# Batch norms in one chain per feature half, other fillers between phases, and recurrent weights loaded in eight pieces

## The edit

- Start: fewer filler products (6, 6 and 3 instead of 12, 9 and 6). VectorE folds the degree's addition and subtraction into one operation, copies the degree row earlier, makes the scaled inverse root once, and forms both parts of `ahath` from PSUM; TensorE no longer waits for operations behind them.
- The recurrent weights come in eight loads of 256 KB between the loads of x, instead of two loads of 1 MB ahead of chunk 4.
- The first batch norm is one chain for each half, with the last chunk's statistics of the second half inside the first chain. The products of the second layer take the first half of chunks 0 and 1 first. Two operations of the affine part are one.
- The bias operands and the graph weights' low parts are made between chunks 3 and 20 of the second layer, instead of ahead of it.
- At the end of the second layer the last statistics come ahead of the last copy, and the last two low weights behind the batch norm. TensorE's fillers (15 instead of 17, with another operand) no longer stand behind the wait for all low weights; that wait is at the first product that reads them.

```diff
--- before.py
+++ after.py
@@ -50,7 +50,10 @@
-WARM_LOAD, WARM_DEGREES, WARM_AHAT, WARM_NORM1, WARM_NORM2 = 12, 9, 6, 27, 17
+WARM_LOAD, WARM_DEGREES, WARM_AHAT, WARM_NORM1, WARM_NORM2 = 6, 6, 3, 22, 15
+LSTM_PIECES = 8
+BN_STEPS = 6
+FIRST_HALVES = ((0, 0), (1, 0), (0, 1), (1, 1))
 BANK_GATE = "igfo"
@@ -298,7 +303,7 @@
...
         early = cell["y"][:, :, :].rearrange("p a (q c) -> p (a q) c", c=P)
-        adj_n, bgr, ahat = early[:, 0, :], early[:, 4:6, :], early[:, 6, :]
+        adj_n, bgr = early[:, 0, :], early[:, 4:6, :]
         ahath = early[:, 1, :].bitcast(F16).rearrange("p (l c) -> p l c", l=2)
...
@@ -487,11 +492,16 @@
...
                 sp.dma_start(dst, src).then_inc(ld_misc, 16)
-            sp.dma_start(wst[:, 0, :], WihT).then_inc(ld_lstm, 16)
-            sp.dma_start(wst[:, 1, :], WhhT).then_inc(ld_lstm, 16)
+
+            def load_lstm(i):
+                src, at = (WihT, WhhT)[i % 2], slice(i // 2 * CH, (i // 2 + 1) * CH)
+                sp.dma_start(wst[:, i % 2, at], src[:, at]).then_inc(ld_lstm, 16)
+
             for k in range(UNROLL, CHUNKS):
...
                 sp.dma_start(x_ring[:, k % UNROLL, :], xn[:, cols(k)]).then_inc(ld_x[k % UNROLL], 16)
+                if 6 <= k < 6 + 3 * LSTM_PIECES and k % 3 == 0:
+                    load_lstm(k // 3 - 2)
...
@@ -533,10 +543,10 @@
...
             keep_warm(ones, ones, WARM_DEGREES)
-            pe.wait_ge(pre_d, 6)
+            pe.wait_ge(pre_d, 7)
             pe.transpose(ps[:, 0, 0:P], tmp[:, 1, :], ident).then_inc(pre_t, 1)
             keep_warm(ones, ones, WARM_AHAT)
-            pe.wait_ge(pre_d, 9)
+            pe.wait_ge(pre_d, 10)
...
@@ -577,17 +587,24 @@
...
             pe.wait_ge(z_cp, CHUNKS)
-            for k in range(CHUNKS):
+
+            def layer2(k, h, n):
+
+                pe.wait_ge(r_act, n)
+                return mm(ps[:, k % UNROLL, :], w2[:, h, :], z[:, h, cols(k)], h == 0, h == HALVES - 1)
+
+            for n, (k, h) in enumerate(FIRST_HALVES):
+                last = layer2(k, h, n + 1)
+                if h == HALVES - 1:
+                    last.then_inc(o_mm, 1)
+            for k in range(2, CHUNKS):
                 if k >= UNROLL:
                     pe.wait_ge(o_cp, k - (UNROLL - 1))
-                for h in range(HALVES):
-                    pe.wait_ge(r_act, k * HALVES + (h + 1))
-                    last = mm(ps[:, k % UNROLL, :], w2[:, h, :], z[:, h, cols(k)], h == 0, h == HALVES - 1)
-                last.then_inc(o_mm, 1)
-
-
-            pe.wait_ge(w_lo, CHUNKS)
-            keep_warm(W[:, 0, 0, 0:P], W[:, 0, 0, 0:CH], WARM_NORM2)
+                layer2(k, 0, k * HALVES + 1)
+                layer2(k, 1, k * HALVES + 2).then_inc(o_mm, 1)
+
+
+            keep_warm(bias1_w[:], bias1_x[:, :, :].rearrange("p b c -> p (b c)"), WARM_NORM2)
             pe.wait_ge(o_cp, CHUNKS)
...
@@ -600,6 +617,8 @@
...
                 if u.p == 1:
+                    if u.k == 0 and g == 0:
+                        pe.wait_ge(w_lo, CHUNKS)
                     pe.wait_ge(h0l_d, chunk_no(g, u.c))
...
@@ -654,7 +673,7 @@
...
                     if kind == "warm":
-                        keep_warm(W[:, 0, 0, 0:P], W[:, 0, 0, 0:CH], j)
+                        keep_warm(bias1_w[:], bias1_x[:, :, :].rearrange("p b c -> p (b c)"), j)
                         continue
...
@@ -751,19 +770,30 @@
...
-            act.wait_ge(bn1_d, 7)
-            for k in range(CHUNKS):
-                for h in range(HALVES):
-                    a(z[:, h, cols(k)], z[:, h, cols(k)], ACT.Relu, bias=bn1[:, 3, h:h + 1],
-                      scale=bn1[:, 2, h:h + 1]).then_inc(r_act, 1)
-                if k == 0:
-                    act.wait_ge(ld_lstm, 32)
+
+            def relu(k, h):
+                a(z[:, h, cols(k)], z[:, h, cols(k)], ACT.Relu, bias=bn1[:, 3, h:h + 1],
+                  scale=bn1[:, 2, h:h + 1]).then_inc(r_act, 1)
+
+            def w_high(k):
                 s = slice(k * WSL, (k + 1) * WSL)
...
+            for k, h in FIRST_HALVES:
+                if k == 0:
+                    act.wait_ge(bn1_d, BN_STEPS * (h + 1))
+                relu(k, h)
+            act.wait_ge(ld_lstm, 16 * LSTM_PIECES)
+            w_high(0)
+            w_high(1)
+            for k in range(2, CHUNKS):
+                for h in range(HALVES):
+                    relu(k, h)
+                w_high(k)
+
             a(warm[:], ident[:, 0:1], ACT.Sigmoid)
-            act.wait_ge(bn2_d, 7)
+            act.wait_ge(bn2_d, BN_STEPS)
...
@@ -844,18 +874,21 @@
...
             dve.wait_ge(pre_d, 3)
-            v.reduce_sum(sm[:, 2:3], tmp[:, 3, :], mybir.AxisListType.X)
-            v.tensor_tensor(sm[:, 3:4], sm[:, 0:1], sm[:, 1:2], ALU.add).then_inc(pre_d, 1)
+            v.reduce_sum(sm[:, 2:3], tmp[:, 3, :], mybir.AxisListType.X).then_inc(pre_d, 1)
             dve.wait_ge(pre_d, 4)
-            v.tensor_tensor(sm[:, 4:5], sm[:, 3:4], sm[:, 2:3], ALU.subtract).then_inc(pre_d, 1)
+            v.scalar_tensor_tensor(out=sm[:, 4:5], in0=sm[:, 0:1], scalar=sm[:, 1:2], in1=sm[:, 2:3], op0=ALU.add,
+                                   op1=ALU.subtract).then_inc(pre_d, 1)
+            dve.wait_ge(pre_t, 1)
+            v.tensor_copy(tmp[:, 2, :], ps[:, 1, 0:P]).then_inc(pre_d, 1)
             dve.wait_ge(pre_p, 3)
             v.tensor_scalar(tmp[:, 1, :], tmp[:, 0, :], sm[:, 5:6], None, ALU.mult).then_inc(pre_d, 1)
+            v.tensor_scalar(sm[:, 3:4], sm[:, 5:6], WS, None, ALU.mult).then_inc(pre_d, 1)
             dve.wait_ge(pre_t, 2)
-            v.tensor_scalar(ahath[:, 0, :], ps[:, 0, 0:P], sm[:, 5:6], WS, ALU.mult, ALU.mult)
-            v.tensor_scalar(ahat, ps[:, 0, 0:P], sm[:, 5:6], None, ALU.mult).then_inc(pre_d, 1)
-            dve.wait_ge(pre_d, 7)
-            v.scalar_tensor_tensor(out=ahath[:, 1, :], in0=ahat, scalar=WS, in1=ahath[:, 0, :], op0=ALU.mult,
-                                   op1=ALU.subtract).then_inc(pre_d, 1)
+            dve.wait_ge(pre_d, 8)
+            v.tensor_scalar(ahath[:, 0, :], ps[:, 0, 0:P], sm[:, 3:4], None, ALU.mult).then_inc(pre_d, 1)
+            dve.wait_ge(pre_d, 9)
+            v.scalar_tensor_tensor(out=ahath[:, 1, :], in0=ps[:, 0, 0:P], scalar=sm[:, 3:4], in1=ahath[:, 0, :],
+                                   op0=ALU.mult, op1=ALU.subtract).then_inc(pre_d, 1)
...
@@ -865,58 +898,61 @@
...
             low(w1h[:, 1, :], w1, w1h[:, 0, :], WS).then_inc(w1_lo, 1)
-            v.tensor_copy(tmp[:, 0, :], ps[:, 1, 0:P]).then_inc(pre_d, 1)
...
-            def z_stats(k):
+            def z_stats(k, h):
                 dve.wait_ge(z_cp, k + 1)
-                for h in range(HALVES):
-                    last = v.bn_stats(stats1[:, h, k, :], z[:, h, cols(k)])
-                last.then_inc(z_st, 1)
+                v.bn_stats(stats1[:, h, k, :], z[:, h, cols(k)]).then_inc(z_st, 1)
...
                 if k >= 2:
-                    z_stats(k - 2)
-            z_stats(CHUNKS - 2)
-            z_stats(CHUNKS - 1)
-
-            def batchnorm(stats_done, stats, mv, bn, vec, d, p):
-
-                b, gamma, beta = vec
-                dve.wait_ge(stats_done, CHUNKS)
-                for h, st in enumerate(stats):
-                    last = v.bn_aggr(mv[:, h, :], st)
-                last.then_inc(d, 1)
-                dve.wait_ge(d, 1)
-                v.tensor_scalar(bn[:, 0, :], mv[:, :, 1], EPS, None, ALU.add).then_inc(d, 1)
-                v.tensor_tensor(bn[:, 3, :], mv[:, :, 0], b, ALU.add).then_inc(d, 1)
-                dve.wait_ge(d, 3)
-                v.tensor_tensor(mv[:, :, 0], b, bn[:, 3, :], ALU.subtract).then_inc(d, 1)
-                dve.wait_ge(p, 1)
-                v.tensor_tensor(bn[:, 2, :], bn[:, 1, :], gamma, ALU.mult).then_inc(d, 1)
-                dve.wait_ge(d, 5)
-                v.tensor_tensor(bn[:, 1, :], mv[:, :, 0], bn[:, 2, :], ALU.mult).then_inc(d, 1)
-                dve.wait_ge(d, 6)
-                v.tensor_tensor(bn[:, 3, :], bn[:, 1, :], beta, ALU.add).then_inc(d, 1)
+                    z_stats(k - 2, 0)
+                    z_stats(k - 2, 1)
+            z_stats(CHUNKS - 2, 0)
+            z_stats(CHUNKS - 2, 1)
+
+            def bn_moments(st, st_s, st_no, mv, bn, b, d, before):
+
+                dve.wait_ge(st_s, st_no)
+                v.bn_aggr(mv, st).then_inc(d, 1)
+                dve.wait_ge(d, before + 1)
+                v.tensor_scalar(bn[:, 0:1], mv[:, 1:2], EPS, None, ALU.add).then_inc(d, 1)
+                v.tensor_tensor(bn[:, 3:4], mv[:, 0:1], b, ALU.add).then_inc(d, 1)
+                dve.wait_ge(d, before + 3)
+                v.tensor_tensor(mv[:, 0:1], b, bn[:, 3:4], ALU.subtract).then_inc(d, 1)
+
+            def bn_affine(mv, bn, gamma, beta, d, p, no, before):
+                dve.wait_ge(p, no)
+                v.tensor_tensor(bn[:, 2:3], bn[:, 1:2], gamma, ALU.mult).then_inc(d, 1)
+                dve.wait_ge(d, before + 5)
```

(73 more changed lines are left out.)

## The computation

```python
x = _layernorm(x + _L0_gnn_ref(x, adj, ...))
x = _layernorm(x + _L1_gnn_ref(x, adj, ...))

def _L0_gnn_ref(features, A, W1, b1, g1, be1, W2, b2, g2, be2):
    A_norm = A + jnp.eye(n, dtype=A.dtype)
    deg = jnp.sum(A_norm, axis=0) + jnp.sum(A_norm, axis=1) - jnp.diagonal(A_norm)
    dinv = jax.lax.rsqrt(deg)
    A_hat = A_norm * dinv[:, None] * dinv[None, :]
    x = jnp.einsum('nm,bmd->bnd', A_hat, features).reshape(-1, d)
    h = jax.nn.relu(_batchnorm(x @ W1.T + b1, g1, be1))      # 256 features, over all 16384 rows
    return _batchnorm(h @ W2.T + b2, g2, be2).reshape(b, n, -1)

def _L1_gnn_ref(x, adj, Wg0, bg0, Wg1, bg1, Wih, Whh, bih, bhh):
    h = jax.nn.relu(jnp.einsum('ts,bsh->bth', adj, x @ Wg0 + bg0))
    h = jax.nn.relu(jnp.einsum('ts,bsh->bth', adj, h @ Wg1 + bg1))
    for p in range(1, 5):     # an LSTM over windows of p rows, its last state put in place of each p-th row
        last = _lstm_last(Wih[p - 1], Whh[p - 1], bih[p - 1], bhh[p - 1], wins)
        h = h.at[:, idx, :].set(last.reshape(Bv, nw, Hd))
    return h
```

## The kernel as it stood

| | |
|---|---|
| time, median of 3 runs | 773.71 us (772.61 to 775.87) |
| profiled execution: its time, its span | 773.39 us, 771.6 us |
| TensorE busy | 736.1 us (95%) |
| VectorE busy | 686.2 us (89%) |
| ScalarE busy | 659.7 us (85%) |
| GpSimd busy | 178.4 us (23%) |
| mean granted TensorE clock over the span | 0.991 |
| chain that ended last | PE 51%, DVE 23%, ACT 20%, issue 4%, POOL 1% |

### Profiler output for the unedited kernel

One profiled execution on the slowest core, in us unless ns is written; L12 is line 12 of the kernel. 1 busy time (PEld: TensorE's weight loads), 2 busy tenths in 40 slices (PEclk: granted clock), 3 DMA queues, 4 the chain that ended last, 5 costly groups with the idle time before them and its releaser, 6 DMA issues.

```text
span 771.6 us, 15048 instructions
## 1 busy us (share of the span) xinstructions
PE 736.1 (95%) x5415; PEld 490.1 (64%) x5415; DVE 686.2 (89%) x1750; ACT 659.7 (85%) x1374; POOL 178.4 (23%) x151
## 2 busy tenths in 40 slices
PE   8999999788999999999999999999999999999992
PEld 7665444354677667756766686668656866656782
DVE  3999988689799999999999999999999999888698
ACT  4999799279789988989898989888988898798785
POOL 3654000111302330233024201411241133100123
PEclk9999999999999999999999999999999999999997
DMA  7442000110100030003000300020002000000002
GB/s 256 135 132 65 1 1 0 55 56 1 55 1 1 1 110 2 2 1 110 2 1 1 110 1 2 14 97 1 1 15 96 3 1 29 28 1 1 1 2 109
DMA packets 16057, 28.97 MB, mean 38 GB/s; under 512 B 2288, under 2 KB 3440, under 8 KB 15728
## 3 DMA queue, kind: packets, MB, share of 16 engines
q1 hardware_dynamic: 15984, 28.02, 11.1%
HBM read 19.62 MB, written 8.39 MB: 36 GB/s over the span
## 4 chain that ended last, share of the span: by engine, by line
PE 51%; DVE 23%; ACT 20%; issue 4%; POOL 1%; DVEq 0%; ACTq 0%; POOLq 0%
PE ps L523 49%; ACT gbuf_x L777 5%; ACT gbuf_y L777 5%; DVE z L990 3%; ACT z L777 3%; DVE lst_y L961 3%; ACT gbuf_x L790 2%; DVE z L1075 2%; PE ps L666 2%; ACT z L803 1%; DVE cell_x L1015 1%; DVE gbuf_x L1009 1%; DVE gbuf_x L1022 1%; DVE gbuf_x L1004 1%; ACT z L790 1%
## 5 line engine op out<-in xcount | busy, mean ns | idle before, releaser
L523 PE MATMUL ps<-z,W 128*128 128x256 f16 (+2 forms) x1872 | 310.0, 317 | 6.5 <-DVE z L1031 6.1
L523 PEld LDWEIGHTS ps<-z,W 128*128 128x128 f16 x1872 | 178.5, 98 | 110.1 <-DVE z L1031 9.0
L777 ACT ACTIVATE gbuf_x<-ps,gbias 128x512 f32<-128x512 f32 (+2 forms) x194 | 119.3, 668 | 4.3 <-PE ps L523 4.2
L777 ACT ACTIVATE gbuf_y<-ps,gbias 128x256 f32<-128x256 f32 (+1 forms) x252 | 114.2, 501 | 8.4 <-PE ps L523 8.3
L523 PE MATMUL ps<-hst_y,W 128*128 128x256 f16 (+1 forms) x840 | 114.5, 286 | 0.0
L777 ACT ACTIVATE z<-ps,gbias 128x336 f32<-128x336 f32 (+2 forms) x178 | 91.7, 577 | 11.6 <-PE ps L523 11.3
L523 PEld LDWEIGHTS ps<-hst_y,W 128*128 128x128 f16 x840 | 81.7, 98 | 21.1 <-DVE hst_y L1031 0.5
L1112 POOL TENSOR_TENSOR lmv_x<-lmv_x,minus_half 128x8 f32<-128x8 f32 x16 | 29.8, 1862 | 173.2 <-DVE lmv_x L981 173.2
L523 PE MATMUL ps<-hst_x,W 128*128 128x512 f16 (+2 forms) x312 | 60.8, 343 | 0.3 <-DVE hst_x L1031 0.2
L523 PE MATMUL ps<-z,hst_x 128*128 128x512 f32 x128 | 55.2, 593 | 1.1 <-ACT z L757 1.1
L862 DVE SCALAR_TENSOR_TENSOR z<-ps,z 128x512 f16<-128x512 f32 x64 | 43.2, 685 | 12.5 <-ACT z L820 7.1
(11 more groups left out here) (160 smaller groups left out, 1411.3 us busy)
## 6 DMA issues: line engine op xcount, KB each, us to landing
gbuf_y<-in_xn_dram SPq DMA_DIRECT2D x32, 256.0 KB, 2.7
z<-in_xn_dram SPq DMA_DIRECT2D x32, 256.0 KB, 3.5
out_dram<-z SPq DMA_DIRECT2D x32, 256.0 KB, 2.0
gbuf_x<-in_WihT_dram SPq DMA_DIRECT2D x1, 1024.0 KB, 5.1
gbuf_x<-in_WhhT_dram SPq DMA_DIRECT2D x1, 1024.0 KB, 7.3
hst_x<-in_W1T_dram SPq DMA_DIRECT2D x1, 128.0 KB, 2.2
hst_x<-in_W2T_dram SPq DMA_DIRECT2D x1, 128.0 KB, 2.9
wg<-in_Wg_dram SPq DMA_DIRECT2D x2, 64.0 KB, 2.5
```

Source lines behind the costliest of these rows:

```text
L523: return pe.matmul(o, w, m, start=start, stop=stop, skip_group_check=True)
L777: a(gate_buf(u, q), gate_bank(g, u, q), ACT.Tanh if q == "g" else ACT.Sigmoid, bias=gbias[:, at:at + 1], scale=scale).then_inc(g_a[t], 1)
```

## Timing with the edit

The edit saved 1.4% of the run time.

The kernel after takes 762.71 us (median of 4 runs, 761.55 to 765.77) against 773.68 us before (4 runs, 772.61 to 775.87): a ratio of 0.9863, with a 95% interval of 0.9836 to 0.989, which is 8.5 to 12.7 us less. The profiled execution of after took 765.77 us, the longest of its four, with a span of 764.0 us and a granted clock of 0.991.

A forecast was written before the change was run, and what follows sets the result against it. Up to the second network's first group the kernel was taken as one chain, mostly TensorE's. Start 3.7, first batch norm 1.3 and second 5.4 us sum to 10.4 us, giving 763.3 us, range 759.5 to 767.5.

The forecast's parts named there:

- Second batch norm: End of layer two: fillers run during the chain instead of behind the low weights' wait, 4.9 us; shorter chain 0.5; together 5.4 us.
- First batch norm: Ahead of layer two: shorter chain saves about 1.9 us; second half's coefficients and two weight conversions delay TensorE, leaving 1.3 us.
- the forecast's mechanism: First batch norm, ScalarE's 4.44 us wait: one of two aggregations, one bn_stats and a step leave the chain, about 1.9 us.
- Start: Kernel's start: fewer fillers, earlier degree-row copy and no late chunk sum to 4.2 us, counted as 3.7 for possibly slow TensorE.
- VectorE's shorter order: Start, TensorE's wait for the degree row's copy: with the copy ahead and a step fewer, 0.8 us more gained.
- VectorE's wait for the transpose: Start: 2.53 us wait for the transpose behind 21 fillers; 12 instead would free nearly all of it.
- The loads: Start: the chunk queued behind 2 MB of recurrent weights came 0.84 us late; moving these loads ends that.
- The sum: Whole kernel: 3.7 + 1.3 + 5.4 = 10.4 us gained, so 763.3 us.
- the loop would pass the gain on whole: Loop behind the changed chain: it keeps its orders, so what the three passages give should reach the end whole.
- The moved bias work: VectorE's bias work between layer-two chunks: should hide behind the ring of PSUM banks; where not, 1 to 3 us come back.
- The way to slower: Start: shorter fillers leave TensorE slow for seven chunks or more, 1.94 us lost each, 14 us and more back: 778 us.

## Looking back

### Why the prediction was right, and where its parts were not

The main cause of the 11.0 us, about half of it, is the second batch norm's passage: TensorE's fillers stood behind a wait for the last low weights and ahead of the transposes that everything waited for. With only that wait moved to the first product that reads the weights, and the fillers started at once, the kernel before fell from 773.86 to 769.64 us (ratio 0.9948, 0.9925 to 0.997), and the passage from 10.09 to 5.48 us. The whole change brings it to 4.86 us. The rest is the start with its loads (3.9 us) and the first batch norm (1.05 us).

- **Second batch norm, forecast 5.4 us.** It gave 5.2 us: 4.6 by the fillers' place (forecast 4.9) and 0.6 by the shorter chain (forecast 0.5). Part of those 4.6 us is speed: before, TensorE had idled 4.12 us and the granted clock was 0.69 from 142 to 146 us, so 17 fillers took 5.53 us where 3.83 us do at full speed. Dropping the fillers instead is nearly as good, 0.84 us worse in the one execution: the transposes then run at 1.2 GHz.
- **First batch norm, forecast 1.3 us.** It gave 1.05 us: with the joint chain for both feature halves and its 27 fillers put back into the kernel after, the passage from the last hidden products (those with W1) to the end of layer two took 63.63 us, as before, against 62.58 us. The first ReLU came early by the forecast's mechanism (ScalarE waited 2.82 instead of 4.44 us, 1.6 us where 1.9 were forecast), but the second half's came only 2.24 us after the first half's (76.95 to 79.19 us), and that sets when the products run through.
- **Start, forecast 3.7 us.** It gave 3.9 us by the last hidden products: 3.09 us at the first aggregation and 0.8 us by the loads. Of the 3.09 us, 2.16 us lie ahead of the transpose (it started at 9.03 us before, at 6.87 us after) and 0.93 us behind it, where VectorE's shorter order was forecast as 0.8. VectorE's wait for the transpose was to go nearly whole; it fell from 2.53 to 0.68 us. The forecast took 0.5 us off for a TensorE not yet at full speed; that did not come (the first 24 aggregation products took 1.54 us after and 1.51 us before), and it made up by luck for the wait that shrank by too little. Giving the kernel after its old filler counts cost 2.22 us, in one execution; since the start of the same instructions varies by more than 1 us, at least 1.2 us of it are shown to be the fillers'.
- **The loads, forecast as a term of their own, the 0.84 us that chunk 4 came late.** That price holds only beside the old start. A load behind 2 MB does not land earlier for what is gained ahead of it: in four executions with the two big loads chunk 4 was issued at 9.70 us and converted at 16.95 to 18.70 us. With these loads put back into the kernel after, ScalarE waited 3.97 us for chunk 4, TensorE fell to 1.2 GHz, and layer two ended 4.90 us later, level with the kernel before; the kernel took 767.03 us. So without the smaller, later loads the shorter start gains next to nothing (the chunk's products start 0.31 us earlier than before), and the fallen clock behind the gap, which the profile of the kernel before doesn't have, ate the split chain's 1.05 us as well. The sum came out right since both parts were made together. The Trainium skill, "DMA: Bandwidth & Descriptors", section "Queues, rings and completion order", says that each DMA engine takes the descriptors of a ring in order; the trace agrees: chunk 4, issued at 9.70 us right behind the two loads, was converted at 16.95 us, and issued at 8.75 us ahead of them it was there before 13.21 us.
- **The sum, 10.4 us.** The marks of the traces give 10.1 us, from the first bias product of lin1 to the first store. The median gives 11.0 us, its interval 8.5 to 12.7. In one execution with the old start and the two big loads ScalarE waited 3.23 us for chunk 4, and layer two ended 3.1 us later than in the profile before, by the load and a fallen clock; that may be the difference, but how often it happens was not measured. That the loop would pass the gain on whole holds for its order of work only: in the two profiled executions 7.6 us of it reached the end, by turns of unequal length (last section).
- **The moved bias work** (forecast to hide, 1 to 3 us if not) hid: by the chains of waits layer two's 128 recorded passes took 55.19 us before, and 55.19 us with this work moved and the first batch norm as before.
- **The way to slower** (a start at low speed for seven chunks) did not come: 12 aggregation products took 0.83 us from the third chunk on, in both kernels. The granted clock, 1.00 in every stretch of the kernel after up to 155 us, proves less than that, as it also reads 1.00 over the first 4 us, where 12 recorded filler passes took 2.93 us (0.24 us each) against 2.18 us for 18 (0.12 us each) in the kernel before from 7.01 us on.

### What to carry to other kernels

Filler work that keeps TensorE fast must wait for nothing and end when the real work is ready: behind a wait it lands on the path, and it is sized anew whenever the chain that it covers changes length (22 fillers under a chain that had 27 cost 1.7 us). Bulk loads for a later phase go behind the loads of the running one, since a full queue ahead of a needed chunk sets a landing time that can eat every gain made before it (4.90 us here). Such parts don't add up one by one: ask of each what the others will make it wait for.

### What the runs showed of the hardware that was not expected

In the two profiled executions a turn of the loop takes 74.6 us or 75.6 us. By the starts of the stores, one of five turns was long before and three of five after, 2.0 us of the 2.5 us by which the profiled executions are closer at the end than at the first store. The timeline of the kernel after, of a short turn and then of a long one:

```profile
338.75 1.80 POOL L1180 TENSOR_TENSOR z<-gbuf_x,z 128x512 f16<-128x512 f32 x1 [1.50 <-ACT z L847]
338.76 0.16 DVE L1035 TENSOR_TENSOR lmv_y<-lmv_y 128x8 f32<-128x8 f32 x1
338.84 0.69 DVE L1061 TENSOR_TENSOR gbuf_x<-gbuf_x 128x512 f32<-128x512 f32 x1
```

```profile
413.35 1.16 POOL L1180 TENSOR_TENSOR z<-gbuf_x,z 128x512 f16<-128x512 f32 x1 [1.49 <-ACT z L847]
413.36 1.16 DVE L1035 TENSOR_TENSOR lmv_y<-lmv_y 128x8 f32<-128x8 f32 x1
414.45 0.68 DVE L1061 TENSOR_TENSOR gbuf_x<-gbuf_x 128x512 f32<-128x512 f32 x1
```

GpSimd and VectorE start within 0.01 us of each other. In the one turn VectorE's tiny product takes 0.16 us and GpSimd's takes 1.80; in the other GpSimd's takes 1.16 us and VectorE's as long. The chain passes through VectorE, so the second costs it 1.0 us. The same two lines read so in both of the other long turns of after (563.55 and 639.15 us), in the long turn of before (572.65 us), and once ahead of the first store in both (263.15 and 273.26 us), so that the lead at the first store is not touched. The Trainium skill, "SBUF — State Buffer", section "SBUF: two separate sides", says that VectorE, with two inputs in SBUF, and a GpSimd instruction that reads SBUF take a shared port pair for a whole instruction, and that the one that starts first blocks the other; the trace agrees on the blocking, with 1.16 us for an operation that takes 0.16. Which one was first it does not show, as GpSimd's record starts 0.01 us ahead in the short turn too. No run here took this pair apart, so the port as the cause is argued, not shown.

The shorter start is open to something alike. In the run with the joint chain and 27 fillers, whose start is that of the kernel after, its timeline from 2 to 12 us has

```profile
6.59 1.17 DVE L880 TENSOR_SCALAR cell_x<-cell_x,sm 128x128 f32<-128x128 f32 x1 [0.55 <-POOL sm L1155]
```

beside a GpSimd operation that began at 6.53 us. The same VectorE operation took 0.29 us in the kernel after, where it began at 6.15 us, ahead of GpSimd's at 6.35 us. TensorE's transpose waited for VectorE, and the first aggregation came at 8.98 instead of 7.98 us; part of this 1.00 us is that the first operands landed 0.44 us later (VectorE's first operation at 4.06 instead of 3.62 us).
